# Two gathers a slot over twelve slots in a software-pipelined convolution and token-attention kernel

### Which function is being tuned?

```python
x32 = x
x = _gn(x)                                   # per image and channel, over its pixels
y = conv(x, conv_w, padding=15, dilation=5)  # 7 x 7, one output channel
y = batch_norm(y + conv_b)
imp = sigmoid(gelu(y))
xs = x * imp
_, idx = top_k(imp.reshape(B, -1), 192); idx = sort(idx)
tokens = take(xs as pixels x channels, idx) + make_pos(H * H, C)[idx]
q, k_, v = split(tokens @ w_qkv.T + b_qkv)   # 8 heads of 4
attn = softmax(q k_^T / 2); o = (attn v) @ w_o.T + b_o
t1 = layernorm(tokens + o); ff = relu(t1 @ w1.T + b1) @ w2.T + b2
t2 = layernorm(t1 + ff)
xs[idx] = t2
out = x32 + xs
```

### What was edited?

The 24 gathers of a group go two to a slot over twelve slots (74 to 85) where they went three to a slot over eight (74 to 81). All stages behind them that use their data, and the splitting of the importances, start four slots later; the list of slots is four longer. The wait ahead of the third gather of a slot (`next_count`) goes. The `in_dmas` slots follow GATHERS. Of the 24 score units, in runs of five slots, the third and fourth run start at 13 and 18 where they started at 10 and 17, so the free slots of the score bank lie at 10 to 12 and not at 15 and 16 from SCORES.

```diff
-        GATHER, GATHERS = 74, (3, 3, 3, 3, 3, 3, 3, 3)
-        REST, SPLIT, PARTS_OUT = 74, (83, 84, 85), 87
-        EMBED, PROJECT, SCORES = 82, 86, 87
-        MIX, NORM, FEED, NORM2 = 114, 115, 118, 120
-        SCATTER, BACK, IMPB = 122, 127, (123, 127, 135, 142)
+        GATHER, GATHERS = 74, (2,) * 12
+        REST, SPLIT, PARTS_OUT = 74, (87, 88, 89), 91
+        EMBED, PROJECT, SCORES = 86, 90, 91
+        MIX, NORM, FEED, NORM2 = 118, 119, 122, 124
+        SCATTER, BACK, IMPB = 126, 131, (127, 131, 139, 146)
...
-        for v, at0 in enumerate((0, 5, 10, 17)):
+        for v, at0 in enumerate((0, 5, 13, 18)):
...
-            def next_count(s):
-                for g, k in at(s, SEARCH, TOPK_STEPS):
-                    pool.wait_ge(cnt_sum, upto(cnt_sum, g, k))
-                if not at(s, SEARCH, TOPK_STEPS):
-                    for g, n in at(s, SCORES, U):
-                        for k in score_at.get(n, [])[-1:]:
-                            pool.wait_ge(s_ok, upto(s_ok, g, k))
...
                     for j, k in enumerate(range(sum(GATHERS[:n]), sum(GATHERS[:n + 1]))):
-                        (next_turn, next_back, next_count)[j](s)
+                        (next_turn, next_back)[j](s)
                         gather(g, k)
```

### What did one profiled run look like?

The page is one execution under the profiler, slowest core; times in us unless marked ns, Lnnn a source line. Parts: engine busy times, 40 slices in busy tenths (PEclk is TensorE's granted clock), DMA queues, the critical chain, the costliest instruction groups (busy, mean ns, idle before and its releaser), DMA issues.

```text
span 1225.6 us, 21628 instructions
## 1 busy us (share of the span) xinstructions
PE 971.3 (79%) x6440; PEld 762.4 (62%) x6440; DVE 835.0 (68%) x2114; ACT 774.3 (63%) x1899; POOL 631.8 (52%) x851
## 2 busy tenths in 40 slices
PE   3986865689888988898889889986786786488676
PEld 2765643577667766776678667865664565366544
DVE  5345776488558967896879677976694676455644
ACT  2545644486547786877688768875866575267543
POOL 4333316632665368546854576557516655562352
PEclk8998988799879999999899999998987589699855
DMA  9998977555566989898989888965453555436778
GB/s 244 314 264 227 272 210 180 146 159 157 133 156 184 266 217 237 236 291 208 233 238 274 228 238 227 265 187 143 132 169 98 132 154 151 123 98 195 212 221 269
DMA packets 176252, 247.82 MB, mean 202 GB/s; under 512 B 65512, under 2 KB 71912, under 8 KB 176136
## 3 DMA queue, kind: packets, MB, share of 16 engines
q1 hardware_dynamic: 167944, 244.03, 71.9%
q0 software_dynamic: 8192, 2.40, 1.5%
HBM read 124.53 MB, written 121.80 MB: 201 GB/s over the span
## 4 chain that ended last, share of the span: by engine, by line
PE 38%; DVE 20%; ACT 12%; issue 9%; DMA 9%; another core or an unknown queue 6%; POOL 5%; SPq 1%; ACTq 0%; DVEq 0%; POOLq 0%
PE cv L527 10%; PE sc L646 7%; PE pp L659 4%; PE xb L511 4%; PE tr L561 3%; DVE res L1350 3%; ACT wgt L843 3%; PE ib L574 2%; ACT pr L872 2%; PE ms L675 2%; DMA table<-xt 2%; DMA X<-in_x 2%; DVE stats L1126 2%; DMA tok_pos<-in_pos,idx 2%
## 5 line engine op out<-in xcount | busy, mean ns | idle before, releaser
L527 PE MATMUL cv<-X,w_conv 128*128 128x330 f32 (+1 forms) x1024 | 302.2, 422 | 11.6 <-issue 5.9
L527 PEld LDWEIGHTS cv<-X,w_conv 128*128 128x128 f32 x1024 | 193.3, 203 | 45.9 <-issue 12.1
L843 ACT ACTIVATE wgt<-ib,eps_col,mom 128x440 f32<-128x440 f32 (+1 forms) x256 | 177.6, 701 | 46.3 <-DVE res L1350 22.0
L1145 DVE TENSOR_SCALAR_CACHE_REDUCE junk<-flat,th 128x379 bf16<-128x379 f32 x200 | 120.6, 603 | 115.3 <-ACT th L829 89.3
L511 PE MATMUL xb<-cst,X 128*110 128x128 f32 x900 | 153.7, 297 | 48.8 <-ACT xt L809 28.3
L646 PE MATMUL sc<-k_b,qm 128*128 128x192 f32 x768 | 172.2, 353 | 16.2 <-DVE pixf L1245 7.3
L1046 POOL TENSOR_SCALAR res<-res,mom 128x440 f32<-128x440 f32 (+1 forms) x152 | 96.0, 634 | 171.0 <-DVE res L1350 169.3
L1350 DVE SCALAR_TENSOR_TENSOR res<-tr,mom,wgt 128x440 f32<-128x440 f32 (+1 forms) x192 | 122.2, 641 | 71.4 <-PE tr L561 31.0
L809 ACT COPY xt<-xb 110x512 f32<-110x512 f32 x225 | 131.6, 585 | 58.9 <-PE xb L511 30.7
L872 ACT ACTIVATE pr<-sc,least 128x192 f32<-128x192 f32 x384 | 137.1, 415 | 31.0 <-DVE least L1314 18.6
L659 PE MATMUL pp<-cst,pr 128*96 128x128 f32 x768 | 122.5, 284 | 33.6 <-ACT pt L883 25.4
(11 more groups left out here) (170 smaller groups left out, 1534.2 us busy)
## 6 DMA issues: line engine op xcount, KB each, us to landing
table<-xt SPq DMA_DIRECT2D x240, 224.0 KB
rt<-table SPq DMA_DIRECT2D x240, 224.0 KB
out<-res SPq DMA_DIRECT2D x320, 137.5 KB
X<-in_x SPq DMA_DIRECT2D x64, 412.5 KB, 6.4
X<-in_x SPq DMA_DIRECT2D x64, 343.8 KB, 6.5
conv_rows<-cvr SPq DMA_DIRECT2D x64, 188.0 KB
y<-conv_rows SPq DMA_DIRECT2D x64, 165.4 KB
out<-res SPq DMA_DIRECT2D x64, 68.8 KB
```

The source lines that it names most:

```text
L527: last = mm(cv[:, 0:CUT[half]], w_conv[:, 4 * q + z], X[:, m % XI, at0:at0 + CUT[half]], start=z == 0, stop=z == 3)
L843: last = A(wgt[:, n % 2, at0:at0 + w], ib[:, at0:at0 + w], ACT.Identity, scale=mom[:, NB * g + b, 2:3], bias=eps_col[:, 1:2])
```

### How long did it take before?

| | |
|---|---|
| median of 3 runs | 1162.87 us (1157.21 to 1165.39) |
| span of the profiled execution | 1225.6 us (the time of that execution itself is not recorded) |
| granted TensorE clock, mean | 0.884 |
| TensorE (PE) busy | 971.3 us, 79% |
| VectorE (DVE) busy | 835.0 us, 68% |
| ScalarE (ACT) busy | 774.3 us, 63% |
| GpSimd (POOL) busy | 631.8 us, 52% |
| 468 to 548 us (80 us, no gathers): PE, DVE, ACT, POOL busy | 70.6, 69.4, 64.0, 46.8 us |
| 548 to 588 us (40 us, gathers of one group): the same | 33.4, 27.2, 28.9, 26.5 us |
| 1024 to 1060 us (36 us, gathers of the last group): the same | 16.2, 13.4, 12.7, 23.8 us |
| chain of work that ended last | PE 38%, DVE 20%, ACT 12%, issue 9%, DMA 9%, unknown queue 6%, POOL 5% |

### What happened to the run time?

The edit hardly moved the run time (-0.43%).

| | median | range | runs |
|---|---|---|---|
| kernel before | 1161.11 us | 1155.13 to 1167.34 | 18 |
| changed kernel | 1155.82 us | 1151.35 to 1158.55 | 18 |

The ratio is 0.9957, with a 95% interval of 0.9940 to 0.9975: the changed kernel is 0.4% faster, about 5 us. Forecast was 1170 us. The profiled execution of the changed kernel has a span of 1154.5 us at a mean granted clock of 0.923.

What follows compares the result with a forecast made beforehand. Time was taken as slots times their lengths, each set by the longest list of work in a slot. 1162.9 + 10.7 (four slots) - 8 (gathers) + 4 (additions) gave about 1170 us, range 1147 to 1188 us.

Steps and rivals of the forecast that it cites:

- Four slots more cost 10.7 us: Whole schedule: four slots leave the full overlap and lengthen the stretches without way back or loads, 4 x (3.81 + 3.02 - 4.16).
- the wider hole of the score units: Score units against picking the pixels: the wider hole resumes at the same place, so it was given nothing.
- The gathers lengthen their slots by 5.4 us a group: Eight three-gather slots: 4.66 us each against 3.98 us; a quarter of 5.4 us saved in some six groups, 8 us.
- GpSimd mostly waits, so its slack absorbs what collides: GpSimd's other work: it mostly waits, above all for VectorE; slack should absorb the scatter sharing slots with a normalisation.
- The additions moved to ScalarE and VectorE cost 4 us: Gather or scatter slots: final additions go from GpSimd to ScalarE, 13 us of work, a third on the path.
- The way to the other side: Gather slots: two gathers restore 3.98 us, 38 us back against 15 us cost, 1140 us; 0.22 for over 1% faster.

### Why the prediction went wrong

The main cause of the measured outcome: in the kernel before, GpSimd had no room for three gathers a slot. Each group of four images has 24 gathers. A gather takes it 1.23 us, 24 take 29.5 us, and it ran them back to back, so that its normalisations for the convolution came late (TensorE waited 25.8 us for them, once 12.8 us in one piece) and the embedding waited for the last gather to land (VectorE, 28.6 us). In the changed kernel the two waits are 4.3 and 4.4 us, and GpSimd's share of the chain of work that ended last is 3% where it was 11%. With a third of the gathers left out, the kernel before ran in 1115.95 us (ratio to the kernel before 0.9631) and the changed kernel in 1149.56 us (0.9930). So that third costs the kernel before 3.7% and the changed kernel 0.3%, and without it the changed kernel, with its later stages and moved additions, is 3.0% slower. The gain of 0.4% that was measured is the small difference of these (3.7 - 0.3 - 3.0; they come from the same runs and have to add up to it). The waits are shown by these runs; where the 3.0% goes is shown in part only.

Point by point:

- **Four slots more cost 10.7 us.** This is the step that failed most. They were priced as slots added and nothing else, by the mean lengths of slots with and without the way back. With the gathers put back to three a slot and all later stages left four slots on, the kernel took 1161.78 us, 0.28% or 3 us above the kernel before (interval 0.00 to 0.56%), where the prediction had 10.7 us. The four slots between the gathers and the embedding gave the gathers time to land: VectorE's wait of 28.6 us was gone in that run. The prediction credited the move with nothing for it. As the price of drain alone the number was nearly right: with the way back alone four slots later still, the kernel took 1164.78 us, 8.5 us more than the changed one by the ratios. It also left out that stages get new neighbours, the wider hole of the score units among them, which it put at nothing. In full groups (2 to 4, with loading, search and way back all in flight), without a third of the gathers, eight gather slots went from 28.8 to 33.0 us, with score units now in the last three of them. Two slots at the end of the search went from 7.0 to 13.2 us (in the full kernels TensorE's waits there rose from 5.2 to 25.0 us); ahead of the first, the second layer normalisation now stands in VectorE's list. No run took these apart.
- **The gathers lengthen their slots by 5.4 us a group, and a quarter of that, 8 us in all, comes back.** The number is near and the reason is wrong, so the nearness is luck. Against that same run with three gathers a slot, the changed kernel takes 0.7% less, and 0.9% less when the additions stay as before: 8 to 11 us. But the slots were not lengthened: in the second trace of the kernel before, the eight gather slots of a full group took 28.8 us with 24 gathers, and with 16 they took 28.8 us too. The 37.2 us that the prediction divided by eight (4.65 us, where it has 4.66) are GpSimd's time from first to last gather; the slots took 36.0 us in the first trace. What three a slot cost lay in the slots behind them, above all in the first two groups, where slots are short: the four slots behind took 24.5 us in group 0, and 15.6 us with 16 gathers.
- **GpSimd mostly waits, so its slack absorbs what collides.** Wrong, and the reason for both steps above. A busy share of 52% says nothing of eight slots in a row in which an engine has 3.7 us of gathers a slot beside its other work, and in which the others are through in 2.2 us (group 0) to 3.6 us (full groups).
- **The additions moved to ScalarE and VectorE cost 4 us.** Right in sign and about right in size: with them as before, the kernel took 1151.96 us, 2.6 us less by the ratios, an amount near the spread of the measurement.
- **What the terms add up to.** The forecast was 6.7 us above the kernel before and the measured time is 5.0 us below it by the ratio, 11.7 us apart. The four slots were 7.5 us cheaper than forecast, the spreading brought 2.8 us more, and the additions cost 1.4 us less. Each of these is known to some 3 us only, and the four slots are priced here with three gathers a slot, where the move also ends a wait; without a third of the gathers, where there is little to end, the two kernels are 33.6 us apart.
- **The way to the other side.** It held that three gathers a slot were what kept those slots long, and that two would let them run at the others' length: 1140 us. It named the right engine and the wrong stretch: the kernel took 1155.82 us. The loss was not in the length of the gather slots but behind them, at the normalisation and at the embedding.
- **The trace that it was read from.** Its span was 1225.6 us beside a median of 1161 us, and 6% of its chain were waits for a releaser that the profile couldn't name. In a second trace of the same kernel, with a span of 1160.5 us and no such wait, the eight gather slots of a full group took 28.8 us and not 36.0 us, and the group 118 us and not 125 us. Longer slots give the gathers room, and VectorE's wait for them was 4.6 us where it is 28.6 us, TensorE's for the normalisations 2.4 us where it is 25.8 us. The very waits that the change removes were hidden, and a lengthening of the gather slots was there that the second trace does not have.

A theory formed afterwards failed too: that group 0's stall of 12.7 us was nearly all of the gain from spreading. With two gathers a slot in group 0 alone the kernel took 1155.76 us, 0.35% under the kernel with three a slot everywhere, against 0.93% for all groups.

### What carries over to other kernels?

Before reading a trace, hold its span against the median of the runs; where they differ by more than the runs do, as by over 5% here, its waits may not be those of the timed runs. Waits for a releaser that the profile can't name are a second sign. In a software pipeline, add up each engine's work by slot and not over the span: an engine that is half idle can still be the one that holds a stretch, and the wait shows stages later, at the first consumer. The time from an engine's first to its last piece of such work is its own list and not the length of the slots; take that from an operation that another engine does once a slot. A stage moved later costs drain, but also gives its inputs time to arrive and gets new neighbours. Leaving out a third of the suspected work in both kernels shows how much of a small net effect is two large ones.

### What did the runs show of the hardware?

An indirect gather of 96 rows holds GpSimd for 0.92 us and its list for 1.23 us, whether a row is 128 bytes (`tok_x`, `tok_pos`) or, as in the gathers of the importances (`tok_imp`), 4 bytes. The Trainium skill, "DMA: Bandwidth & Descriptors", section "SWDGE vs HWDGE vs iDMA", says that descriptors of DMAs issued from GpSimd are computed by software on its cores; the trace agrees in that GpSimd itself is held, by gathers that are 1.23 us apart, 21 in a row from 194.65 to 220.4 us in the second trace of the kernel before.

A stall of TensorE costs more than its length. Stretches of the second trace of the kernel before, around the stall of 12.8 us; in each row the stretch and its length, the busy us of TensorE, its weight loads, VectorE, ScalarE and GpSimd, then granted clock, DMA share and GB/s:

```profile
195.00:210.00 15.00, 12.76 (x70) 8.29 (x70) 13.46 (x33) 9.81 (x30) 11.34 (x13) 1.00 0.91 240
210.00:223.00 13.00, 0.46 (x4) 0.21 (x2) 1.81 (x6) 1.16 (x4) 10.28 (x14) 0.64 0.48 135
223.00:230.00 7.00, 6.60 (x15) 3.55 (x16) 2.31 (x9) 1.14 (x3) 6.08 (x8) 0.50 0.11 27
```

The granted clock was full (2.4 GHz) before it, fell while TensorE stood, and was at half (1.2 GHz) for the 7 us behind it: four convolution matmuls of the same size took 2.54 us after the stall and 1.28 us before it. The Trainium skill, "TensorE: Matmul & The Clock Gate", section "Part 1: The HAM clock gate", states that an idle array is taken down to 1.2 GHz; the trace agrees, at 0.50 in the third row.
